# Counting degrees once per piece of edges, from one-hots summed on VectorE

**Profile.** How to read it: one execution, slowest core, us unless ns; L and a number is a source line. 1 busy time by engine, 2 the same in 40 slices (tenths; PEclk the granted TensorE clock), 3 DMA queues, 4 the chain that set the end, 5 groups by cost and what they waited for, 6 DMA issues and landing times. The chain is left out here.

```text
span 638.9 us, 8861 instructions
## 1 busy us (share of the span) xinstructions
PE 568.7 (89%) x3200; PEld 443.6 (69%) x3200; DVE 307.9 (48%) x586; ACT 204.8 (32%) x382; POOL 247.0 (39%) x312
## 2 busy tenths in 40 slices
PE   2679999999999988999989999999999999619994
PEld 1558677867787866887768688777888889514441
DVE  5983536643645344553545363576934615240111
ACT  2961134532433322333233420348311412201110
POOL 3306364655565654565646450011001001033772
PEclk9688999999999998999999999999999999957998
DMA  8477255564656664565679830008100072783651
GB/s 235 158 240 203 80 149 156 172 173 140 177 171 167 174 176 111 149 188 150 171 233 298 284 103 17 0 1 270 24 1 0 5 256 65 262 305 114 195 190 48
DMA packets 35946, 96.04 MB, mean 150 GB/s; under 512 B 5166, under 2 KB 5406, under 8 KB 35778
## 3 DMA queue, kind: packets, MB, share of 16 engines
q0 software_dynamic: 17520, 56.58, 30.2%
q1 hardware_dynamic: 18383, 38.89, 19.3%
HBM read 82.64 MB, written 13.65 MB: 151 GB/s over the span
## 5 line engine op out<-in xcount | busy, mean ns | idle before, releaser
L625 POOL DMA_INDIRECT ring<-x_rows,idx x180 | 179.3, 996 | 69.6 <-issue 45.7
L1341 PE MATMUL bank<-ring,oh 125*125 125x512 f16 x360 | 93.8, 398 | 13.8 <-DVE oh L1018 12.3
L811 ACT ACTIVATE ering<-bank,nmax 125x256 f32<-125x256 f32 x160 | 62.9, 475 | 101.0 <-PE bank L1292 45.1
L1114 DVE TENSOR_REDUCE nmax<-bank 125x2 f32<-125x512 f32 x80 | 51.4, 685 | 45.0 <-PE bank L1292 44.9
L659 POOL TENSOR_SCALAR tmp<-mv 125x4 f32<-125x4 f32 (+1 forms) x6 | 1.5, 248 | 165.7 <-DVE mv L892 108.8
L1341 PEld LDWEIGHTS bank<-ring,oh 125*125 125x125 f16 x360 | 36.4, 139 | 33.0 <-DVE oh L1018 15.7
L1292 PE MATMUL bank<-fw,yT 128*128 x104 | 48.4, 611 | 0.5 <-issue 0.5
L620 POOL COPY idx<-icol 128x6 int32 x30 | 5.6, 188 | 98.7 <-PE bank L1343 76.9
L1414 PE MATMUL bank<-v,ering 125*128 125x65 f32 x320 | 41.9, 274 | 0.7 <-ACT ering L811 0.7
L1414 PEld LDWEIGHTS bank<-v,ering 125*128 125x128 f32 x320 | 39.0, 192 | 1.1 <-issue 1.0
L1292 PE MATMUL bank<-kv,eqT 128*125 128x65 f32 x320 | 38.7, 268 | 0.0
(11 more groups left out here) (224 smaller groups left out, 1238.0 us busy)
## 6 DMA issues: line engine op xcount, KB each, us to landing
fw<-in_L_ffn_W SPq DMA_DIRECT2D x3, 1024.0 KB, 7.6
fw<-in_L_ffn_W SPq DMA_DIRECT2D x1, 3072.0 KB, 16.6
ring<-x_rows,idx POOLq DMA_INDIRECT x180, 3.7
gst<-in_x SPq DMA_DIRECT2D x10, 224.0 KB
acc_kept<-gst SPq DMA_DIRECT2D x10, 224.0 KB
acc<-acc_kept SPq DMA_DIRECT2D x1, 2240.0 KB
wqk<-in_L_mix_Wqkv SPq DMA_DIRECT2D x1, 2048.0 KB, 10.0
w1s<-in_L_mix_W SPq DMA_DIRECT2D x1, 2048.0 KB, 27.1
```

The lines of the kernel that those rows point to most:

```text
L625: gp.indirect_dma_start(out=ring[:, b, :].bitcast(F32), out_offset=None, in_=d_x16, in_offset=bass.IndirectOffsetOnAxis(ap=idx[:, b:b + 1] ...
L811: e = nc.scalar.activation(ering[:, 2 * (t % 2) + w, i * NF:(i + 1) * NF], bank[0:T, i * NF:(i + 1) * NF], ACT.Exp, bias=nmax[:, g % 4, i: ...
L1114: nc.vector.tensor_reduce(out=nmax[:, g % 4, :], in_=bank[0:T, :].rearrange("p (i f) -> p i f", i=2), op=ALU.max, axis=AX, negate=True).th ...
L1341: nc.tensor.matmul(P[AGG][0:T, :], oh[:, b, :], ring[0:T, b, k * D:(k + 1) * D], start=opens and k == 0, stop=False, skip_group_check=True)
```

**Starting point.**

| what | value |
|---|---|
| device time, median of 3 | 640.42 us (638.0 to 641.96) |
| profiled execution | 640.75 us, span 638.9 us |
| TensorE matmuls (PE), busy | 568.7 us, 89% of the span |
| TensorE weight loads (PEld), busy | 443.6 us, 69% |
| VectorE (DVE) busy | 307.9 us, 48% |
| ScalarE (ACT) busy | 204.8 us, 32% |
| GpSimd (POOL) busy | 247.0 us, 39% |
| first and last degree matmul | 69.2 and 386.1 us |

**Reference program.**

```python
agg = jax.ops.segment_sum(x[src], dst, num_segments=num_nodes)      # 1250 x 512
deg = jax.ops.segment_sum(jnp.ones_like(dst, dtype=x.dtype), dst, num_segments=num_nodes)
deg = jnp.maximum(deg, 1.0)
agg = agg / deg[:, None]
return x + alpha * (agg @ W.T + b)
```

**Modification.** VectorE adds the six one-hots of a piece, after writing them, with three additions: the first three to the last three at once (375 columns), then two additions of 125 columns. TensorE does the 512-column products of all six visits and then one degree matmul with the sum, after waiting for it. The sums stay exact, as a one-hot's entries are 0 or 1. To make room for the sums, four constants of the routing move into memory that is in use until the attention layer is over, so that GpSimd writes them only after the first transposition of the attention's output.

```diff
+    oh_sum = at("oh_sum", [T, HALVES, 3, T], F16, o_sum)
...
-    lower = small("lower", [T, NB, NB], F32)
-    many = small("many", [T, NT, NB], F32)
-    trib = small("trib", [T, 128], BF16)
-    onesb = small("onesb", [T, 128], BF16)
+    lower = at("lower", [T, NB, NB], F32, o_late)
+    many = at("many", [T, NT, NB], F32, o_late + 256)
+    trib = at("trib", [T, 128], BF16, o_late + 576)
+    onesb = at("onesb", [T, 128], BF16, o_late + 832)
...
+        sum_ready = [sem(f"sum_ready{h}") for h in range(HALVES)]
...
+            filled(gp, ("attT", 0))
             link(nc.gpsimd.memset(onesb[:, :], 1.0))
...
                     in1=iota[:, 0:T].unsqueeze(1).to_broadcast([T, VISITS, T]), op0=ALU.add, op1=ALU.is_equal
                     ).then_inc(oh_ready[h], 1)
+                ve.wait_ge(oh_ready[h], turn[h])
+                b = h * VISITS
+                link(nc.vector.tensor_tensor(oh_sum[:, h, :, :], oh[:, b:b + 3, :], oh[:, b + 3:b + 6, :], ALU.add))
+                link(nc.vector.tensor_tensor(oh_sum[:, h, 0, :], oh_sum[:, h, 0, :], oh_sum[:, h, 1, :], ALU.add))
+                nc.vector.tensor_tensor(oh_sum[:, h, 0, :], oh_sum[:, h, 0, :], oh_sum[:, h, 2, :],
+                                        ALU.add).then_inc(sum_ready[h], 1)
                 ve.reg_add(place_, place_, VISITS)
...
                     for k in range(2):
                         nc.tensor.matmul(P[AGG][0:T, :], oh[:, b, :], ring[0:T, b, k * D:(k + 1) * D],
                                          start=opens and k == 0, stop=False, skip_group_check=True)
-                    ins = nc.tensor.matmul(P[DEG][0:T, 0:1], oh[:, b, :], one16[:, 0:1], start=opens, stop=False,
-                                           skip_group_check=True)
+                pe.wait_ge(sum_ready[h], turn[h])
+                ins = nc.tensor.matmul(P[DEG][0:T, 0:1], oh_sum[:, h, 0, :], one16[:, 0:1], start=first, stop=False,
+                                       skip_group_check=True)
                 ins.then_inc(used_half[h], 1)
```

More of the change, by code:

```diff
@@ L218, in build @@
     o_idx = place(HALVES * VISITS * 4)
+    o_sum = place(HALVES * 3 * T * 2)
     o_g = place(18400)
@@ L271, in build @@
     GC = CH[0][1]
+    o_late = o_q + up(MC * GC * 4)
+    assert o_late + 1088 <= o_q + ROWS
     gf = at("gf", [128, MC, GC], F32, o_q)
```

**After the run.** Faster: a run takes 1.4% less time than it did.

The changed kernel takes 632.24 us (median of 4, 630.22 to 634.56), the kernel before beside it 641.19 us. The ratio is 0.9856 with a 95% interval of 0.9823 to 0.989, so the change makes it faster by 1.1 to 1.8%. The prediction said 633.9 us, between 629.5 and 638.5. The span of the profiled execution fell from 638.9 to 630.4 us.

The account below looks back on a forecast made before the run. The prediction took TensorE to set the pace through the graph part. From 640.4 us it took 8 us for the removed degree matmuls and added 1.5 us for the additions: about 633.9 us, between 629.5 and 638.5.

Parts of the forecast that it names:

- 8 us less TensorE time: Graph part, TensorE: taking away 150 of 180 degree matmuls is worth 4.5 to 9 us, taken as 8 us.
- 1.5 us more for the additions: Graph part: additions delay VectorE's next maximum or read-out and ScalarE's exponentials; some reaches TensorE where head pairs begin, charged 1.5 us.
- TensorE sets the pace: Graph part: TensorE is busy 40.00 and 36.80 us in two 40 us stretches, VectorE only 19 to 20 us.
- The price of a narrow matmul: Degree matmul in each visit on TensorE: 0.03 us to the next start, or 0.06 us with 0.43 us per wide pair.
- The reason for that price: TensorE, behind a one-column degree matmul: the next weight load has nothing to hide behind, so the price exceeds 0.03 us.
- the 1 us: VectorE, each piece: three additions with links take about 1 us, 30 us over 30 pieces, on a half idle engine.
- The sizes of the single additions: VectorE, by the one-hots' 0.94 us for 750 columns: 0.47 us for 375 columns, about 0.2 us for each 125.

**Why the prediction was right, and which of its terms was not.**

The kernel became 1.4% faster (632.24 us beside 641.19 us, ratio 0.9856, interval 0.9823 to 0.989) because TensorE, which is busy nearly all the time in the graph part, has 150 fewer narrow matmuls there, each worth 0.058 us: five fewer in each of the 30 pieces, whose twelve wide matmuls of 512 columns stay. With that part of the change alone, and no additions, the 29 pieces behind the first took 306.75 us, as with the whole change (307.00 us), against 314.45 us before. (The total of that kernel, 637.33 us, is no measure of this, as its wrong degrees give the routed layer at the end one tile of rows more.) With everything but that part, additions, buffers, moved constants and the wait, the kernel took 641.18 us, ratio 1.0001 (0.9966 to 1.0037). The prediction had the kernel 1.0% faster, 8 us less TensorE time and 1.5 us more for the additions; it fell short on both terms, which measured 8.7 us and nothing.

**TensorE sets the pace.** The prediction read this from stretches of 40 us in which TensorE was busy for all or nearly all of the time. It holds: from the first piece to the 24th every piece added 0.26 to 0.33 us to the gain, with nothing absorbed, 6.66 us over 23 pieces. Later 1.5 us went to a lower clock, told below.

**The price of a narrow matmul.** The prediction had two readings of it: 0.03 us, the distance from the degree matmul's start to the next start, and 0.06 us, with the length of two wide products taken as 0.43 us from the float32 products of 512 columns elsewhere in the kernel. It took 8 us for all, near the second. That was the right reading and a little low: a visit (two wide products, and before also a degree matmul) went from 0.49 to 0.44 us and a piece from 2.96 to 2.67 us. Across the whole time, 30 pieces at 0.29 us make 8.7 us. The distance to the next start shows half of the price. In the kernel before, one visit of the 29th piece has its first wide product at 375.42 us, right behind a degree matmul. What follows it, cut to single rows:

```profile
375.67 0.38 PE L1341 MATMUL bank<-ring,oh 125*125 125x512 f16 x1
375.88 0.17 PE L1343 MATMUL bank<-one,oh 125*125 125x1 f16 x1
```

So that first wide product has the next start 0.25 us behind its own (375.42 to 375.67), and its twin 0.21 us (375.67 to 375.88): the other half of the price stands there. That the first is shown as started while it still waits for its weights is the likely reading, and no run shows it.

**The reason for that price.** The prediction said that behind a matmul of one column the next weight load has nothing to hide behind. Three runs bear it out. With the six narrow matmuls of a piece moved behind the wide ones they cost 0.052 us each on the mean, and the kernel took as long as before (640.72 us, ratio 1.0007). With 64 columns of ones in place of one, a visit stayed at 0.49 us. With each narrow matmul split into two that load 64 and 61 columns of weights, the two ran side by side and the next two followed after 0.03 us, where whole ones follow each other after 0.058 us. So the columns of weights set the price, and 64 streamed columns are as free as one. That it is the load itself which takes the time, and nothing else that goes with those columns, fits all three and was not told apart.

The Trainium skill's page "TensorEngine Tiling (Array Packing)", section "Instruction Overhead", says that a matmul of one column takes as long as one of 60; the runs agree, with 0.49 us for a visit with either 1 or 64 columns. The page "TensorE: Matmul & The Clock Gate", section "Step-by-step: what each phase is for", says that a weight load's time goes with its columns, and the split loads agree (0.03 us against 0.058 us). Its section "LDWEIGHTS (loading the stationary operand)" gives columns divided by 1.2 in nanoseconds, which makes an estimate of 104 ns for 125 columns; here narrow matmuls, each with such a load of its own, followed each other every 58 ns at a granted clock of 1.00, and the measurement decides.

**What the additions cost.** The prediction charged 1 us of VectorE per piece and 1.5 us of the whole for work that comes later. They push VectorE's next work back by 0.90 us per piece, near the 1 us; but TensorE lost nothing that can be seen. It never waited for a sum, as it reaches the degree matmul 2.64 us after its first product, while the sum is there 0.9 us after the one-hots; and its wait for one-hots stayed at 12.2 us. The charge of 1.5 us for them was mis-sized, it should have been nothing: with the additions in place and TensorE's work as before, 23 pieces took 245.54 us against 245.61 us, and with the change but without the additions they took 239.12 us against 238.95 us. The slack has an end, though. With the additions done twice, TensorE lost 0.9 us at one place early on, and the kernel took 636.32 us (ratio 0.9914, 0.9878 to 0.9949); most of the loss in its profile lies in a stretch of lower granted clock behind a late gather, whose tie to the additions is open.

The sizes of the single additions were taken from the rate of the one-hots, 1.25 ns per column. The wide one took 0.358 us where that gave 0.47 us. From 125 to 375 columns the time grew by 131 ns, 0.52 ns per column. The Trainium skill's page "VectorE: DVE Perf Modes", section "What auto-detection actually checks", says that the engine takes its 2x mode for an instruction whose tensors are all 16 bits wide with a step of one, and that `tensor_tensor` reaches it. The 0.52 ns per column of the additions, less than half of the one-hots' 1.25 ns, agrees, though no run here has the same addition in another mode.

**What was given back.** Between the ends of pieces 24 and 25 the gain was not 0.29 us but a loss of 1.25 us: 17.45 us with the change, 16.20 us before. The timeline of the changed kernel has this piece as follows:

```profile
323.37 4.38 PE L1353 MATMUL bank<-ring,oh 125*125 125x512 f16 x12 [2.06 <-DVE oh L1024]
327.55 0.21 PE L1356 MATMUL bank<-one,oh_sum 125*125 125x1 f16 x1
```

Its twelve wide matmuls take 4.18 us from start to start (323.37 to 327.55) and not 2.64. The first of the same piece in the kernel before, behind the same idle time of 2.1 us:

```profile
330.57 0.65 PE L1341 MATMUL bank<-ring,oh 125*125 125x512 f16 x2 [2.08 <-DVE oh L1018]
```

The granted clock tells why, in the changed kernel from 322 us and then in the kernel before from 330 us, with the same piece:

```profile
322.00:326.00 4.00, 2.63 (x9) 1.58 (x10) 3.38 (x7) 0.96 (x3) 0.00 (x0) 0.80 0.81 265
326.00:330.00 4.00, 4.00 (x26) 3.19 (x25) 1.29 (x2) 1.96 (x6) 1.15 (x2) 0.77 1.07 259
```

```profile
330.00:334.00 4.00, 3.43 (x22) 2.48 (x23) 1.80 (x3) 2.18 (x5) 0.16 (x1) 1.00 1.00 341
```

The column ahead of the last two is the granted clock: 0.80 and 0.77 with the change, so part of those stretches ran at 1.2 GHz instead of 2.4, and 1.00 before, there as in the 4 us ahead of it. The fall is in the profiles of all three kernels with one degree matmul per piece (the changed one, the one without additions, and the one with the additions twice: 17.45, 17.11 and 17.60 us), and in none of the five with at least six (16.20 to 16.27 us), one profile of each. So in these profiles it goes with what was taken from TensorE, not with the additions. Why the clock tips here was not tried.

About 0.6 us came back further on, where the wait for late gathers was 0.6 us and not 1.4 us as before. So 7.45 us of the profiled gain lie between pieces 1 and 30; the other 1.0 us of the 8.5 us in span (638.9 to 630.4) lies in front of them and behind them, half a microsecond each, which is less than the executions of one kernel differ by. The prediction had no term for the clock. That its charge for the additions, 1.5 us, has the size of what the clock cost is chance; the sum, 6.5 us, stayed 2.0 us short of the 8.5 us in span, and without that charge it would have come nearer.

**What to carry to other kernels.**

A matmul that streams few columns is paid by its columns of weights: here 0.058 us with 125 of them, whether it streams 1 or 64 columns. Where many such matmuls share the moving operand and only their sum is wanted, adding the weights on an engine with idle time turns them into one, and what it costs is read from what that engine has to do next, not from its busy share. Price such a matmul by how much shorter the whole group becomes without it, not by the distance to the start behind it.

**What the hardware did that was not expected.**

- Two narrow matmuls with weights of 64 and 61 columns, which write different rows of one bank, ran side by side: they started within 0.01 us of each other, and a pair followed a pair after 0.03 us, where matmuls with 125 columns of weights followed each other after 0.058 us. The change from whole to half-sized weights cost time both ways: the first narrow one started 0.10 us later (2.74 us against 2.64 us behind the first wide one), and the product behind them started 0.10 us after the last pair.
- After the same idle time of 2.1 us the granted clock fell to 0.80 and 0.77 in two stretches of 4 us in the changed kernel and stayed at 1.00 in the kernel before. The three profiles with one degree matmul per piece show the fall at this place, the five with six or more don't. At the 17th piece, behind an idle time of 2.6 us in all eight profiles, seven show a fall (0.57 from 240 to 244 us in the kernel before) and the one with the split loads doesn't. What in the work decides it was not tried.
- Numbers decide the length of a later stage: with other degrees the routed layer needed 14 tiles of rows instead of 13, 3.87 us more, more than a third of the 8.95 us that the change gained.
